# A selective scan in which three of sixteen state products are made with tokens on partitions and turned by TensorE

**Profile.** One profiled execution on the slowest core, in us unless ns is written; L12 is line 12 of the kernel. 1 busy time (PEld: TensorE's weight loads), 2 busy tenths in 40 slices (PEclk: granted clock), 3 DMA queues, 4 the chain that ended last, 5 costly groups with the idle time before them and its releaser, 6 DMA issues. The chain is left out here.

```text
span 1710.6 us, 27193 instructions
## 1 busy us (share of the span) xinstructions
PE 1424.3 (83%) x7023; PEld 824.8 (48%) x7023; DVE 1426.2 (83%) x2037; ACT 1083.6 (63%) x2195; POOL 1272.3 (74%) x1105
## 2 busy tenths in 40 slices
PE   3588889888888888888888888774299999999966
PEld 1233334333333343333433433332299989999932
DVE  3699999999998999999999989895377777777735
ACT  2765865866757667667576676654267666676635
POOL 3166688888887888888888878897476766777753
PEclk9699999999999999999999999987599999999989
DMA  6121222232322222323232223223444444444456
GB/s 74 57 75 61 90 88 102 86 118 79 112 91 98 92 99 86 113 86 110 81 104 98 99 86 110 73 79 97 116 120 134 128 121 134 131 129 128 110 225 267
DMA packets 120667, 183.33 MB, mean 107 GB/s; under 512 B 47604, under 2 KB 97408, under 8 KB 110279
## 3 DMA queue, kind: packets, MB, share of 16 engines
q1 hardware_dynamic: 95622, 133.56, 25.4%
q0 software_dynamic: 21440, 42.26, 7.2%
q10 hardware_dynamic: 3456, 5.79, 1.0%
HBM read 127.01 MB, written 56.47 MB: 107 GB/s over the span
## 5 line engine op out<-in xcount | busy, mean ns | idle before, releaser
L759 POOL TENSOR_TENSOR hc<-hs_wd,cs_bd 128x1024 f32<-128x1024 f32 x256 | 604.6, 2362 | 111.2 <-DVE hs_wd L940 67.0
L940 DVE TENSOR_TENSOR_SCAN hs_wd<-dA,pD 128x1024 f32<-128x1024 f32 x256 | 585.0, 2285 | 7.8
L1257 PE MATMUL pY<-hc,ident 128*128 128x512 f32 x1024 | 506.6, 613 | 2.8 <-POOL hc L759 2.0
L1504 POOL DMA_INDIRECT expert_out<-yo,xr x286 | 284.9, 996 | 129.8 <-issue 98.5
L929 DVE TENSOR_TENSOR pD<-du,pB 128x1024 f32<-128x1024 f32 x256 | 314.0, 1226 | 37.2 <-PE pB L1248 13.4
L1257 PEld LDWEIGHTS pY<-hc,ident 128*128 128x128 f32 x1024 | 198.0, 197 | 194.8 <-issue 176.2
L569 ACT ACTIVATE dA<-delta,a_neg 128x512 f32<-128x512 f32 x256 | 182.8, 714 | 138.6 <-DVE hs_wd L940 83.6
L821 POOL DMA_INDIRECT expert_rows<-rows,slu x224 | 227.3, 1015 | 51.5 <-issue 47.5
L1566 DVE TENSOR_SCALAR ut<-pU,bu 128x256 f32<-128x256 f32 x286 | 125.5, 480 | 112.2 <-PE pU L1634 111.8
L572 ACT ACTIVATE dA<-delta,a_neg 128x511 f32<-128x511 f32 x256 | 181.2, 708 | 0.0
L1650 PE MATMUL pO<-hs_wd,it 128*128 x1144 | 174.2, 288 | 0.0
(11 more groups left out here) (218 smaller groups left out, 2036.3 us busy)
## 6 DMA issues: line engine op xcount, KB each, us to landing
cs_bd<-c_rows SPq DMA_DIRECT2D x64, 1024.0 KB, 4.7
xr<-expert_rows SPq DMA_DIRECT2D x143, 194.0 KB
yk<-expert_out SPq DMA_DIRECT2D x16, 1024.0 KB, 7.2
expert_out<-yo,xr POOLq DMA_INDIRECT x286
xa<-in_L_attn_x_dram SPq DMA_DIRECT2D x16, 256.0 KB, 3.0
xb<-in_L_attn_x_dram SPq DMA_DIRECT2D x16, 256.0 KB, 3.2
x_mid<-x1s SPq DMA_DIRECT2D x16, 256.0 KB, 2.5
xm<-x_mid SPq DMA_DIRECT2D x16, 256.0 KB
```

The source lines that it names most:

```text
L759: nc.gpsimd.tensor_tensor(hc[:, n % RING].rearrange("p (h l) -> p h l", h=HALF), hs[:, n % RING].rearrange("p (h l) -> p h l", h=HALF), cs ...
L940: nc.vector.tensor_tensor_scan(hs[:, n % RING], dA[:, n % RING], pD[:], 0.0, ALU.mult, ALU.add).then_inc(S["h_done"], 1)
L1257: last = mm(pY[:, h * L:(h + 1) * L], ident[:], hc[:, n % RING, h * L:(h + 1) * L], start=(n == 0), stop=(n == NS - 1))
L1504: nc.gpsimd.indirect_dma_start(yk_d, bass.IndirectOffsetOnAxis(ap=ids[:, u, sx, ID:ID + 1], axis=0), yo[:, u % 4, sx, :], None, bounds_che ...
```

**Timings so far.**

| | us |
|---|---|
| median of 3 runs | 1710.81 (1708.28 to 1712.05) |
| the profiled execution | 1712.5, its span 1710.6 |
| TensorE busy | 1424.3 (83%) |
| VectorE busy | 1426.2 (83%) |
| ScalarE busy | 1083.6 (63%) |
| GpSimd busy | 1272.3 (74%) |

**Computes.**

```python
deltaA = jnp.exp(jnp.einsum('bld,dn->bldn', delta, A))       # d = 256 channels, n = 16 states
deltaBu = jnp.einsum('bld,bln,bld->bldn', delta, B, u)

def step(h, inp):
    dA, dBu, Ct = inp
    h = dA * h + dBu
    y = jnp.einsum('bdn,bn->bd', h, Ct)
    return (h, y)
```

**Patch.** For states 6, 8 and 14 the product of du and B is no longer made by `drive`. TensorE transposes B once a batch (`turn_b`) and du in two halves (`turn_du`), ScalarE copies both to SBUF (`keep_bt`, `keep_duT`), and for each of the three states ScalarE scales the turned du, token by token on partitions, with the column of B (`scale_b`, four instructions); TensorE transposes the result in eight pieces into pD (`turn_back`). `spread_b` and `drive` leave these states out. The batch statistics (`pre_stats`) move from slot 9 to slot 5, and lose one wait. The turned du lies in the buffer az, the second of the scaled products in zt.

```diff
--- before.py
+++ after.py
@@ -292,6 +292,17 @@
         hp = sb("hp", [P, JT, TOPK, NE])
         idb = sb("idb", [P, JT], U32)
 
+        turned_in = (6, 8, 14)
+        others = [n for n in range(NS) if n not in turned_in]
+        ORD, TRN = len(others), len(turned_in)
+        bt = sb("bt", [P, JT, NS])
+        ms = sb("ms", [P, JT, DI])
+        duT = az[:].rearrange("p (j c) -> p j c", j=JT)
+        ms_of = [ms, zt[:].rearrange("p (j c) -> p j c", j=JT), ms]
+
+        def ordinal(b, n):
+            return b * ORD + others.index(n)
+
         pY = ctx.enter_context(nc.psum_tensor("pY", [P, HALF * L], F32))
         pB = [bank("pB0"), bank("pB1")]
 
@@ -338,7 +349,7 @@
             pre var_ready r1_ready r12_ready m12_ready h_ready hT_ps hT_ready xs_ps xs_ready res_ps
             sres_ready silu_ready dr_ps bc_ps dr_ready bcf_ready hi_ready mid_ps mid_ready lo_ps s_ready dt_ps z_ready
             ln_ready pre_act rs_act delta_ready du_ready
-            b_ps da_ready c_out c_in0 c_in1 dbu_ready h_done hc_ready hc_used
+            b_ps bt_ps bt_ready dut_ps dut_ready ms_ready tm_ps da_ready c_out c_in0 c_in1 dbu_ready h_done hc_ready hc_used
             skip_ready post y3_ready op_ps or_ready xr_ready
             m3_ready xn_ready xnT_ps xnT_ready rhi_ready rest_ps rr_ready rmid_ready low_ps rows_ready lg_ps lg_done
             m_ready ex_ready rk_ps rk_done slots_ready post_act sc_done meta
@@ -528,6 +539,7 @@
             def pre_z(b, p, h):
                 if h == 0 and not early(b, 1):
                     act.wait_ge(S["delta_ready"], b)
+                    act.wait_ge(S["tm_ps"], (b - 1) * TRN + 2)
                 act.wait_ge(S["dt_ps"], 2 * b + h + 1)
                 nc.scalar.activation(zt[:, h * L:(h + 1) * L], pP[:], ACT.Identity,
                                      bias=dtb[:, h:h + 1]).then_inc(S["z_ready"], 1)
@@ -536,6 +548,7 @@
                 act.wait_ge(S["bc_ps"], b + 1)
                 if not early(b, 1):
                     act.wait_ge(S["c_out"], b * 16)
+                    act.wait_ge(S["bt_ps"], b)
                 nc.scalar.activation(bcf[:], pQ[0:2 * NS, :], ACT.Copy
                                      ).then_inc(S["bcf_ready"], 1)
                 nc.scalar.activation(bcs[:, p], pQ[0:96, :], ACT.Copy
@@ -558,6 +571,34 @@
                 act.wait_ge(S["pre_act"], 2 * b + 2)
                 nc.scalar.activation(az[:], az[:], ACT.Ln, bias=one_col[:]
                                      ).then_inc(S["ln_ready"], 1)
+
+            def keep_bt(b):
+                act.wait_ge(S["bt_ps"], b + 1)
+                nc.scalar.activation(bt[:], pQ[:, 0:JT * NS].rearrange("p (j n) -> p j n", j=JT),
+                                     ACT.Copy).then_inc(S["bt_ready"], 1)
+
+            def keep_duT(b, half):
+                if half == 0:
+                    act.wait_ge(S["delta_ready"], b + 1)
+                act.wait_ge(S["dut_ps"], 2 * b + half + 1)
+                nc.scalar.activation(duT[:, 2 * half:2 * half + 2],
+                                     pQ[:].rearrange("p (j c) -> p j c", j=2), ACT.Copy
+                                     ).then_inc(S["dut_ready"], 1)
+
+            def scale_b(b, i):
+
+                if i == 0:
+                    act.wait_ge(S["bt_ready"], b + 1)
+                    act.wait_ge(S["dut_ready"], 2 * b + 2)
+                    if not early(b, 1):
+                        act.wait_ge(S["tm_ps"], b * TRN)
+                elif i == 2:
+                    act.wait_ge(S["tm_ps"], b * TRN + 1)
+                for j in range(JT):
+                    last = nc.scalar.activation(
+                        ms_of[i][:, j], duT[:, j], ACT.Identity,
+                        scale=bt[:, j, turned_in[i]:turned_in[i] + 1])
+                last.then_inc(S["ms_ready"], 1)
 
             def decay(b, p, n):
                 g = b * NS + n
@@ -700,12 +741,23 @@
                     ahead = following(b, p, n, AHEAD)
                     if ahead:
                         decay(*ahead)
+                    if n == 1:
+                        keep_bt(b)
+                    elif n == 3:
+                        keep_duT(b, 1)
+                        scale_b(b, 0)
+                    elif n == 4:
+                        scale_b(b, 1)
+                    elif n == 6:
+                        scale_b(b, 2)
                     if not early(b, 1):
                         post(b - 1, 1 - p, n)
                     if n == 7:
                         skip(b, p)
                     if not late(b, 1):
                         pre(b + 1, 1 - p, n)
+                    if n == 2:
+                        keep_duT(b, 0)
                     if not late(b, 2):
                         norm(b + 2, p, n)
 
@@ -730,7 +782,8 @@
                         rows[:, b % 2, :, 0:3 * DM], ACT.Copy).then_inc(S["copied"], 1)
 
             act.wait_ge(S["y3_ready"], NB - 1)
-            act.wait_ge(S["dbu_ready"], (NB - 1) * NS)
+            act.wait_ge(S["dbu_ready"], (NB - 1) * ORD)
+            act.wait_ge(S["dut_ps"], 2 * (NB - 1))
             copy_rows(NB - 2)
             act.wait_ge(S["hc_ready"], NB * NS)
             nc.scalar.activation(keep["hs_wd"][:], keep["w_all"][:, 8 * CW:], ACT.Copy)
@@ -765,7 +818,8 @@
             def pre_du(b, p):
                 pool.wait_ge(S["delta_ready"], b + 1)
                 if not early(b, 2):
-                    pool.wait_ge(S["dbu_ready"], (b - 1) * NS)
+                    pool.wait_ge(S["dbu_ready"], (b - 1) * ORD)
+                    pool.wait_ge(S["dut_ps"], 2 * (b - 1))
                 nc.gpsimd.tensor_tensor(du[:, p].rearrange("p h l -> p (h l)"), delta[:, p],
                                         xs[:, p].rearrange("p h l -> p (h l)"), ALU.mult
                                         ).then_inc(S["du_ready"], 1)
@@ -909,8 +963,6 @@
 
             def pre_stats(b, p):
                 dve.wait_ge(S["xa_in"], b * 16 + 16)
-                if not early(b, 2):
-                    dve.wait_ge(S["skip_ready"], b - 1)
                 stats(xa, st, S["pre"], b * PRE)
                 aggregate(mv[:, b % 4], st, S["var_ready"])
 
@@ -923,17 +975,21 @@
                 g = b * NS + n
                 if n == 0:
                     dve.wait_ge(S["du_ready"], b + 1)
-                dve.wait_ge(S["b_ps"], g + 1)
+                i = ordinal(b, n)
+                dve.wait_ge(S["b_ps"], i + 1)
                 if not early(g, 1):
                     dve.wait_ge(S["h_done"], g)
                 nc.vector.tensor_tensor(
                     pD[:].rearrange("p (h l) -> p h l", h=HALF), du[:, p],
-                    pB[n % 2][:].rearrange("p (o l) -> p o l", o=1).to_broadcast([P, HALF, L]),
+                    pB[i % 2][:].rearrange("p (o l) -> p o l", o=1).to_broadcast([P, HALF, L]),
                     ALU.mult).then_inc(S["dbu_ready"], 1)
 
             def scan(b, n):
                 g = b * NS + n
-                dve.wait_ge(S["dbu_ready"], g + 1)
+                if n in turned_in:
+                    dve.wait_ge(S["tm_ps"], b * TRN + turned_in.index(n) + 1)
+                else:
+                    dve.wait_ge(S["dbu_ready"], ordinal(b, n) + 1)
                 dve.wait_ge(S["da_ready"], g + 1)
                 if not early(g, RING):
                     dve.wait_ge(S["hc_ready"], g - RING + 1)
@@ -1091,7 +1147,7 @@
                         post_hot(b - 1)
                     elif n == 15:
                         post_sum(b - 1, 1 - p)
-                if n == 9 and not late(b, 2):
+                if n == 5 and not late(b, 2):
                     pre_stats(b + 2, p)
 
             def heavy(b, p, n):
@@ -1105,7 +1161,7 @@
                     scan(b, n)
                     light(b, p, n)
                     after = following(b, p, n, 1)
-                    if after:
+                    if after and after[2] not in turned_in:
                         drive(*after)
                     heavy(b, p, n)
 
@@ -1225,6 +1281,8 @@
                    ).then_inc(S["dt_ps"], 1)
 
             def pre_bc(b, p):
+                if not early(b, 1):
+                    pe.wait_ge(S["dut_ready"], 2 * b)
                 if not early(b, 2):
                     pe.wait_ge(S["x1_ready"], b - 1)
                 for h in range(HALF):
@@ -1240,13 +1298,46 @@
                    ).then_inc(done, 1)
 
             def spread_b(b, p, n):
-                g = b * NS + n
+                i = ordinal(b, n)
                 if n == 0:
                     pe.wait_ge(S["s_ready"], b + 1)
-                if not early(g, 2):
-                    pe.wait_ge(S["dbu_ready"], g - 1)
-                mm(pB[n % 2][:], sel[:, n, :], bcs[:, p], start=True, stop=True
+                if not early(i, 2):
+                    pe.wait_ge(S["dbu_ready"], i - 1)
+                mm(pB[i % 2][:], sel[:, n, :], bcs[:, p], start=True, stop=True
                    ).then_inc(S["b_ps"], 1)
+
+            def turn_b(b):
```

(42 more changed lines are left out.)

**After the run.** New time over old: 1.0148, so slower.

The changed kernel takes 1735.43 us (median of 4 runs, 1734.09 to 1738.76) where the kernel before took 1709.55 us beside it: 1.0148 times as long, 95% interval 1.013 to 1.0167, or 26 us more. The profiled execution took 1734.09 us, with a span of 1732.3 us.

The account below looks back on a forecast made before the run. VectorE was taken to set the scan's pace, with TensorE nearly as full; with the 3.8 us saved already counted, late starts lose 1 to 3 us net a batch, 16 to 45 us over fifteen: 1728 us, range 1680 to 1762.

Parts of the forecast that it names:

- TensorE is nearly as full as VectorE, and has no room in the first slots of a batch: Scan over batches: a gather, a projection and the spread of B take TensorE some 3.65 us, the same as the scan's step.
- One wait in slot 2: TensorE, slot 2: waits some 1.4 us until ScalarE has copied du's first half; a present wait gives back 0.9.
- the scan of state 6 comes 2.7 us later, 1.4 us of it net of the moved statistics: TensorE reaches slot 5 some 2 us later, then needs 0.9 us for eight transposes; state 6's scan starts 2.7 us later.
- keep the lateness: States 8 and 14 stay as late as state 6, because TensorE still carries two gathers and the projections before them.
- three products off VectorE save 3.8 us a batch, 61 us in all: VectorE, each batch's scan: three of sixteen products removed, 3 x (1.23 + 0.04) us, if TensorE and ScalarE deliver on time.
- ScalarE's scalings delay silu, and with it the logits: ScalarE, slots 3 to 6: twelve scalings, 5.6 us, delay silu, hence dr, B's split and the logits VectorE waits for.
- TensorE makes up its lateness and 3.3 us a batch remain saved: TensorE recovers in idle time, transposes hide behind VectorE's light work: 1661 us; chance of faster by over 0.2% 0.35.

**Why the change made the kernel slower, and where the prediction stood.**

The change takes 48 products of 1.23 us from VectorE in the scan phase, has ScalarE and TensorE make them, and the kernel went from 1709.55 to 1735.43 us. The forecast was 1728 us, slower, with a range of 1680 to 1762 us.

**The main cause: the three products come late through TensorE, and their removal was worth little to begin with.** Three steps lead from the kernel before to the changed one. With the three products merely left out and nothing in their place, the kernel took 1696.86 us, and the kernel before 1713.3 us beside it: the most that could be won was 16 us, not 61. With all of the change but the eight transposes that turn each scaled product back, it took 1715.01 us on the same chip, 18 us more: that is the turning of B and du, ScalarE's copies and scalings and the moved statistics. The turning of B and du alone accounts for most of it, since the changed kernel with B and du turned once for all took 1721.11 us, 14 us less than with both turned in every batch (17 us by the ratios). Turning back then costs the last 20 us (24 by the ratios). 18 and 20 us paid for 16 us won make 22 us of the 26 us measured; by the ratios, each to the kernel before on the same chip, 17 and 24 us paid for 16 us won make the whole. The moved statistics were not run alone, and the steps act on each other: each is worth this much in this order.

**The step that TensorE is nearly as full as VectorE, and has no room in the first slots of a batch.** Right. After the change VectorE waits for the turned product before 44 scans, 53.0 us in all, and in the batch looked at 1.59, 1.01 and 0.35 us before states 6, 8 and 14. TensorE worked without a gap from slot 3 on, and came to the eight transposes 1.8 us after the scan that frees their PSUM tile. One wait in slot 2, for ScalarE's copy of half of du, was forecast at 1.4 us and is 1.32 us. With the turning taken out, the wait before state 6 went from 1.59 to 0.47 us in one batch, and from 30.0 to 5.4 us over all.

**The step that the scan of state 6 comes 2.7 us later, 1.4 us of it net of the moved statistics.** Too high. In nine of the fifteen batches from the second on it came 1.5 us later, 0.3 us or so net, and in five 2.4 us. The forecast had TensorE 2 us late in slot 5, and it was 0.64 us late in the batch looked at: in slot 0 the turning of B stands where TensorE waits for VectorE anyway, and 0.76 us of idle time is left behind it. The five later batches are those in which TensorE's first gather ran at a low clock (3.2 to 3.6 us for what else takes 1.88). Before the change such a start was made up by slot 6 in each of the six batches that had it; after it TensorE has no slack left there. States 8 and 14 did not just keep the lateness either: in the batch looked at it was down to 0.26 us at state 12, and slots 13 and 14 made it anew. That the total came out near, 26 us where the sum had 17, is in part luck, because two costs that were not foreseen filled the gap: a wait of 1.04 us for the spread of B at state 13, and the longer delta.

**The step that three products off VectorE save 3.8 us a batch, 61 us in all.** This was the wrong step, the term that was mis-sized: with the products simply absent the kernel gained 16 us, or 1.0 us a batch. Two limits lie just below VectorE's work. One is the chain of ScalarE and TensorE in slots 7 to 12: skip, table load, silu, table load, then a projection and the split of B, with the spreads of the current batch's B queued among them on TensorE. With three products left out VectorE's waits for those spreads went from 13.4 to 41.9 us; that this chain is the limit is read from the trace and was not tried by a run of its own. The other is GpSimd. delta = max(z, 0) + az, which VectorE makes in slot 13 for the next batch, reads two SBUF tiles, and it doesn't finish until 1.1 us after the end of GpSimd's multiply that runs beside it. With one product less in front of it, VectorE came to it 1.1 us sooner and it took 3.40 us, not 2.27. Leaving out the product of state 14 alone won 8 us of 20. The Trainium skill, "SBUF — State Buffer", section "SBUF: two separate sides", says that a VectorE instruction with two SBUF inputs and a GpSimd instruction that reads SBUF hold the port pair they share exclusively, whoever starts first, for the whole instruction. The trace agrees on the blocking: 1.08 to 1.10 us from GpSimd's end to delta's end, while a delta that did not wait took 1.22 us. It does not agree on who wins as far as starts show it: in the changed kernel a delta that began 0.24 us before the multiply was blocked all the same.

**The step that ScalarE's scalings delay silu, and with it the logits.** Not borne out as a cost. They take about 5 us a batch, and with them cut to one small instruction each the kernel took 1735.09 us, the same within the interval.

**The rival that TensorE makes up its lateness and 3.3 us a batch remain saved.** No kernel here comes near the 1661 us of that account. Even without any replacement of the products it would have been 1697 us.

Two things stay open. Whether turning the third state, 14, helps at all: with states 6 and 8 alone the ratio was 1.0179 (1.0156 to 1.0203) against 1.0148 (1.013 to 1.0167). And how the loss divides between TensorE's fuller program by itself and its stretches of low clock, which no run here could take away.

**What to carry to other kernels.**

Before work is moved off the engine that looks like the limit, run the kernel with that work just left out: here this would have shown a ceiling of 16 us for 61 us of VectorE's time, less than the replacement cost. Here VectorE was busy for 95% and TensorE for 87% of the scan phase, and one PSUM tile was passed between them: a product made by ScalarE and TensorE in turn came only as early as TensorE, the fuller of these two, and each piece added to TensorE's program delayed what stood behind it. Look also at what an instruction will meet when it starts sooner: delta, reached 1.1 us earlier, ended at the same time.

**What the runs showed of the hardware.**

The f32 transposes of 128x128 are cheap on TensorE: eight of them took 0.87 us from start to the next instruction, 0.11 us each, at a granted clock of 1.00.

Which of delta and GpSimd's multiply ran first can't be read from their starts when these are close. In the changed kernel the multiply began 0.24 us after delta, and delta still ended 1.1 us after it, having taken 3.70 us. In the kernel without state 14's product a lead of 0.16 us was enough in one batch, and one of 0.83 us in another, where delta took 1.22 us and GpSimd 2.60 us instead of 2.36. DVE and POOL in the changed kernel:

```profile
267.71 3.70 DVE L971 SCALAR_TENSOR_TENSOR delta<-zt,az 128x1024 f32<-128x1024 f32 x1
267.95 2.36 POOL L812 TENSOR_TENSOR hc<-hs_wd,cs_bd 128x1024 f32<-128x1024 f32 x1
```

TensorE's clock fell to the lower of its two levels behind some idle stretches in the scan phase. In the kernel before without three products, it did so behind the 2.79 us of idle time at silu (windows of PE, PEld, DVE, ACT and POOL busy us, then granted clock, DMA share, GB/s):

```profile
708.00:712.00 4.00, 1.21 (x3) 0.30 (x2) 3.96 (x6) 3.95 (x4) 3.97 (x5) 1.00 0.16 51
712.00:716.00 4.00, 4.00 (x7) 1.53 (x6) 3.82 (x7) 3.96 (x12) 3.53 (x3) 0.57 0.79 284
```

A mean of 0.57 means 1.2 GHz for most of these 4 us; the projection took 2.96 us and not the 1.98 us of other batches. The same idle stretch did not always do it. In the changed kernel TensorE sits idle for 1.91 us ahead of the first gather of nearly every batch; in one batch the clock stayed at 1.00 behind it, in another it was 0.57 in the 4 us from 771.42 us on:

```profile
350.29 0.39 PE L1306 MATMUL pB<-bcs,sel 96*128 96x512 bf16 x1 [1.91 <-DVE pD L982]
350.51 1.88 PE L1348 MATMUL pY<-hc,ident 128*128 128x512 f32 x4
...
771.44 0.39 PE L1306 MATMUL pB<-bcs,sel 96*128 96x512 bf16 x1 [1.91 <-DVE pD L982]
771.66 3.39 PE L1348 MATMUL pY<-hc,ident 128*128 128x512 f32 x4
```

The scan of state 6 came 24.44 us after the batch's first scan in the one, and 25.30 us in the other. In the kernel before, batches with a mean clock of 1.00 took 67.3 to 67.8 us, and those with 0.95 took 69.0 to 71.1 us. So a wait that TensorE is given can cost more than its length, where no slack stands behind it.
